# A two-layer cross-attention kernel with an MLP: the up product with weights as the moving operand, and a LayerNorm end shared between two engines

**Profiler page.** One profiled execution on the slowest core, in us unless ns is written; L12 is line 12 of the kernel. 1 busy time (PEld: TensorE's weight loads), 2 busy tenths in 40 slices (PEclk: granted clock), 3 DMA queues, 4 the chain that ended last, 5 costly groups with the idle time before them and its releaser, 6 DMA issues.

```text
span 227.2 us, 5526 instructions; the slowest of 8 cores (224.2 to 227.2 us)
## 1 busy us (share of the span) xinstructions
PE 211.4 (93%) x1410; PEld 188.7 (83%) x1410; DVE 170.8 (75%) x381; ACT 143.7 (63%) x302; POOL 144.3 (64%) x222
## 2 busy tenths in 40 slices
PE   6399997899789999999999899999999999999795
PEld 5299885698778999999998588998888999978595
DVE  2155666999999969688946978999999978795522
ACT  4347646568658667686846457588778765764261
POOL 1027759987968968656970994368998866083500
PEclk9859889999999999999999999999999999999999
DMA  4983998365473442437110047826632122000000
GB/s 97 303 261 117 241 197 314 127 199 216 123 251 114 144 162 97 170 113 229 50 50 0 0 136 202 259 81 155 155 131 95 15 82 87 10 0 0 3 0 23
DMA packets 9245, 28.44 MB, mean 125 GB/s; under 512 B 1152, under 2 KB 1920, under 8 KB 9216
## 3 DMA queue, kind: packets, MB, share of 16 engines
q1 hardware_dynamic: 9216, 28.10, 40.2%
HBM read 27.96 MB, written 0.13 MB: 124 GB/s over the span
## 4 chain that ended last, share of the span: by engine, by line
PE 78%; DVE 9%; issue 5%; DMA 3%; ACT 2%; SPq 1%; POOL 0%; DVEq 0%; ACTq 0%; POOLq 0%
PE cmix_ps L1020 18%; PE scores_ps L888 17%; PE g_ps L888 8%; PE x_ps L1031 7%; PE pT_ps L993 7%; PE q_bank L888 6%; PE pT_ps L888 4%; PE cmix_ps L888 4%; DMA raw_vo<-weights 3%; PE pT_ps L1001 1%; PE q_bank L914 1%; PE pT_ps L1193 1%; PE x_ps L888 1%; DVE cT_raw L685 1%; PE g_ps L1091 1%
## 5 line engine op out<-in xcount | busy, mean ns | idle before, releaser
L330 POOL TENSOR_TENSOR w_kq_parts<-raw_kq,w_kq_parts 128x256 fp32r<-128x256 f32 x72 | 51.1, 741 | 28.9 <-ACT w_kq_parts L437 28.9
L330 POOL TENSOR_TENSOR w_vo_parts<-raw_vo,w_vo_parts 128x256 fp32r<-128x256 f32 x72 | 54.1, 782 | 16.4 <-ACT w_vo_parts L437 16.4
L1020 PE MATMUL cmix_ps<-probsT,c_parts 128*128 128x256 f32 x384 | 49.8, 284 | 0.1
L1020 PEld LDWEIGHTS cmix_ps<-probsT,c_parts 128*128 128x128 f32 x384 | 47.5, 191 | 0.4 <-issue 0.3
L465 ACT ACTIVATE cT_raw<-scores_ps,softmax_stats 128x512 f32<-128x512 f32 x33 | 22.7, 689 | 10.9 <-DVE softmax_stats L672 9.9
L480 ACT ACTIVATE probsT<-pT_ps 128x512 fp32r<-128x512 f32 (+1 forms) x34 | 18.5, 585 | 12.2 <-PE pT_ps L993 12.0
L663 DVE TENSOR_REDUCE softmax_stats<-scores_ps 128x1 f32<-128x512 f32 x33 | 22.4, 680 | 1.7 <-PE scores_ps L888 1.5
L437 ACT ACTIVATE w_kq_parts<-raw_kq 128x1024 fp32r<-128x1024 f32 x18 | 19.1, 1063 | 4.8 <-DMA raw_kq<-weights 3.8
L694 DVE TENSOR_TENSOR probsT<-pT_ps,probsT 128x512 fp32r<-128x512 f32 (+1 forms) x34 | 21.3, 665 | 1.0 <-ACT probsT L480 0.2
L993 PE MATMUL pT_ps<-ident,cT_raw 128*128 128x128 f32 x132 | 19.4, 276 | 2.2 <-DVE cT_raw L685 0.9
L888 PE MATMUL scores_ps<-kS,qS 128*128 128x512 f32 x66 | 18.8, 405 | 1.3 <-ACT qS L446 1.3
(11 more groups left out here) (131 smaller groups left out, 423.7 us busy)
## 6 DMA issues: line engine op xcount, KB each, us to landing
raw_vo<-weights SPq DMA_DIRECT2D x19, 512.0 KB, 3.9
raw_kq<-weights SPq DMA_DIRECT2D x18, 512.0 KB, 5.5
pair_rows_sb<-pair_rows SPq DMA_DIRECT2D x16, 384.0 KB, 4.9
raw_kq<-weights SPq DMA_DIRECT2D x2, 256.0 KB, 4.5
cT_raw<-cT SPq DMA_DIRECT2D x1, 512.0 KB, 9.2
c_raw<-c_rows SPq DMA_DIRECT2D x1, 512.0 KB, 7.8
stage_bias<-stage_bias_rows SPq DMA_DIRECT2D x3, 128.0 KB, 5.4
xT_raw<-xT SPq DMA_DIRECT2D x1, 128.0 KB, 2.3
```

Of the source, the lines that this page charges most:

```text
L330: ins = nc.gpsimd.tensor_tensor(wS[half][:, s, LO, at], raw[half][:, n % RAW_SLOTS, at], wS[half][:, s, HI, at].bitcast(F32), ALU.subtract)
L1020: ins = nc.tensor.matmul(cmix_ps[:, j], cS[:, s, c, j * P:(j + 1) * P], probsT[:, part, c], start=(c == 0 and (part, s) == (HI, LO)), stop ...
```

**Timings so far.**

| | before |
|---|---|
| time, median of 3 runs | 228.53 us (228.19 to 229.76) |
| the profiled execution's own time | 228.71 us |
| its span, slowest core (all cores) | 227.2 us (224.2 to 227.2) |
| TensorE busy | 211.4 us, 93% of the span |
| VectorE, ScalarE, GpSimd busy | 75%, 63%, 64% |
| chain that ended last | TensorE 78%, VectorE 9%, issue 5%, DMA 3% |
| mean granted TensorE clock by core | 0.972 to 0.993 of full speed |

**Computes.**

```python
# x: (4, 256, 256), ctx: (4, 512, 256), D = 256, 16 heads of 128, F = 1024
x = x + alpha * softmax((x @ w_q.T) @ (ctx @ w_k.T).T / 16) @ (ctx @ w_v.T) @ w_o.T      # stage 0
for l in (1, 2):                                                                       # two layers
    h = layer_norm(x) * ln_scale + ln_offset
    q, k, v = (h @ wq + bq), (ctx @ wk + bk), (ctx @ wv + bv)       # split into 16 heads
    k, v = concat(k, bias_k), concat(v, bias_v)                     # one more key and value
    x = x + softmax(q @ k.T / sqrt(128)) @ v @ wo + bo
h = layer_norm(x) * ln_mlp_scale + ln_mlp_offset
out = x + gelu(h @ w_fc1 + b_fc1) @ w_fc2 + b_fc2
```

**Change tried.** The up product is turned around. The transposed `h` is now the stationary operand, and the weights move past it in four chunks of 256 features; the result stands with the query rows on the partitions. The bias of the up product can then no longer be added per partition: it is loaded as one row and put into the four PSUM banks by matmuls of a one-row `ones` against it, ahead of the last LayerNorm's transposes, and the up product accumulates on it. The GELU runs on chunks of 256 columns, TensorE transposes its result block by block, and the high and low parts are taken from the transposed result in PSUM. For every LayerNorm, ScalarE now writes the high parts of `h` straight from PSUM, with scale and offset in the same instruction, while VectorE makes the full values, one half each in turn; the transposes go to two PSUM banks. GpSimd waits, after its reciprocal root, until the normalized rows are written. The matmuls without a reader ahead of the last transposes go from nine to five. The up product no longer waits for the weights of the down product.

```diff
 
 
-START_FILL, QUERY_FILL, KEY_FILL = 8, 2, (2, 0, 4, 4, 0, 9, 0, 7)
+START_FILL, QUERY_FILL, KEY_FILL = 8, 2, (2, 0, 4, 4, 0, 5, 0, 7)
+
+
+UP_CHUNKS, UP_W = 4, F // 4
 
 
 BV, BIAS_V = 0, HEADS
 LAYER_COLS = 2 * HEADS
 LN_AT = LAYERS * LAYER_COLS
-FC1_AT = LN_AT + 3 * 2 * DC
-ALPHA_AT = FC1_AT + FC
+ALPHA_AT = LN_AT + 3 * 2 * DC
 VECS = ALPHA_AT + 1
...
     pair_row_dram = dram("pair_rows", [LAYERS * PAIRS, 3 * PW])
     row_dram = dram("stage_bias_rows", [LAYERS + 1, D])
+    up_bias_dram = dram("up_bias_row", [1, F])
     out_dram = dram("out", [QN, D], "ExternalOutput")
...
 
         bcast_ps, out_ps = pT_ps[:, 0], columns(pT_ps[:, 2:4])[:, 0:D]
-        lnT_ps = x_ps[:, 0]
+        lnT_ps = (x_ps[:, 0, 0], pT_ps[:, 0, 0])
         key_ps = (scores_ps[:, 0], scores_ps[:, 1], columns(g_ps[:]), q_bank[:], columns(cmix_ps[:]), columns(x_ps[:]))
         vo_ps = columns(cmix_ps[:]).rearrange("p (c d) -> p c d", d=D)
         cvo_ps = [bank.rearrange("p (c d) -> p c d", d=D) for bank in (columns(x_ps[:]), q_bank[:])]
-        up_banks = (scores_ps[:, 0], scores_ps[:, 1], columns(g_ps[:]), columns(cmix_ps[:]))
+        up_ps = [bank[:, 0:UP_W] for bank in (scores_ps[:, 0], scores_ps[:, 1], columns(g_ps[:]), columns(cmix_ps[:]))]
+        geluT_ps = [bank[:, 0:UP_W].rearrange("p (f q) -> p f q", q=QN) for bank in (columns(pT_ps[:, 0:2]), q_bank[:], columns(x_ps[:]), scores_ps[:, 0])]
 
...
         spread, mix_sum, v_add, mix_full = (c_raw[:, i * 2 * QN:(i + 1) * 2 * QN].rearrange("p (a q) -> p a q", a=2) for i in range(4))
         h_full = q_rows[:].rearrange("p (c q) -> p c q", c=DC)
-        gelu_full = c_raw[:].rearrange("p (f q) -> p f q", q=QN)
+        gelu_full = c_raw
+        up_bias = pair_rows[0:1].rearrange("p n r w -> p (n r w)")[:, 0:F]
         ident, ones = sb("ident", [P, P]), sb("ones", [P, P])
...
                 if n % PAIRS == PAIRS // 2:
                     load_stage_bias(layer_of(n)[0] + 1)
+                if n == UP_BLOCK - 3:
+                    sp.wait_ge(q_rows_ready, UP_BLOCK - 1)
+                    sp.wait_ge(products_ready, UP_BLOCK - 1)
+                    sp.dma_start(up_bias, up_bias_dram).then_inc(d_up_bias, 16)
             sp.wait_ge(result_ready, 1)
...
                 pool.wait_ge(var_ready, k + 1)
                 nc.gpsimd.tensor_tensor(rstd[:], var[:], minus_half[:], ALU.pow).then_inc(rstd_ready, 1)
+                pool.wait_ge(xn_ready, k + 1)
 
...
                 nc.scalar.activation(mixS[:, HI], mix_sum, ACT.Copy).then_inc(x_hi, 1)
 
+            def normalized_hi(k):
+                act.wait_ge(lnT_done, k + 1)
+                for c in range(DC):
+                    if c:
+                        act.wait_ge(h_full_ready, 2 * k + 1)
+                    nc.scalar.activation(hT[:, HI, c], lnT_ps[c], ACT.Identity, bias=ln_vec(k, 1, c), scale=ln_vec(k, 0, c)).then_inc(h_hi, 1)
+
             def context_outputs_hi(j):
...
             nc.scalar.activation(cS[:, HI].rearrange("p c d -> p (c d)"), c_raw[:], ACT.Copy).then_inc(c_in_hi, 1)
             keys_hi(0, 3)
+            keys_hi(0, 4)
+            normalized_hi(0)
             split_hi(5, 0)
-            keys_hi(0, 4)
             keys_hi(0, 5)
...
                 if l + 1 < LAYERS:
                     for k in range(5, 2 * KEY_PAIRS[l + 1] - 4):
+                        if k == 2 * KEY_PAIRS[l + 1] - 5:
+                            normalized_hi(l + 1)
                         keys_hi(l + 1, k)
                 else:
                     nc.scalar.activation(warm[:], ones[:, 0:1], ACT.Gelu)
-
-            for f in range(FC):
-                act.wait_ge(up_done, f + 1)
-                nc.scalar.activation(gelu_full[:, f], up_ps(f), ACT.Gelu, bias=vecs[:, FC1_AT + f:FC1_AT + f + 1]).then_inc(gelu_done, 1)
-                if f % 2:
-                    at = slice(f - 1, f + 1)
-                    act.wait_ge(gelu_done, f + 1)
-                    nc.scalar.activation(geluS[:, HI, at], gelu_full[:, at], ACT.Copy).then_inc(gelu_hi, 1)
+                    normalized_hi(LAYERS)
+
+            def gelu(i):
+                act.wait_ge(up_done, i + 1)
+                nc.scalar.activation(gelu_full[:, i * UP_W:(i + 1) * UP_W], up_ps[i], ACT.Gelu).then_inc(gelu_done, 1)
+
+            def geluT_hi(i):
+                act.wait_ge(geluT_done, i + 1)
+                nc.scalar.activation(geluS[:, HI, 2 * i:2 * i + 2], geluT_ps[i], ACT.Copy).then_inc(gelu_hi, 1)
+
+            gelu(0)
+            gelu(1)
+            geluT_hi(0)
+            gelu(2)
+            gelu(3)
+            geluT_hi(2)
+            geluT_hi(3)
 
...
                 keys_meanwhile(LN_KEYS)
                 dve.wait_ge(lnT_done, k + 1)
-                for c in range(DC):
-                    ins = nc.vector.tensor_scalar(h_full[:, c], lnT_ps[:, c], ln_vec(k, 0, c), ln_vec(k, 1, c), ALU.mult, ALU.add)
-                link(ins)
-                nc.vector.tensor_copy(hT[:, HI], h_full).then_inc(h_hi, 1)
-                dve.wait_ge(h_hi, k + 1)
+                for c in (1, 0):
+                    if c == 0:
+                        dve.wait_ge(h_hi, 2 * k + 1)
+                    nc.vector.tensor_scalar(h_full[:, c], lnT_ps[c], ln_vec(k, 0, c), ln_vec(k, 1, c), ALU.mult, ALU.add).then_inc(h_full_ready, 1)
+                dve.wait_ge(h_full_ready, 2 * k + 2)
+                dve.wait_ge(h_hi, 2 * k + 2)
                 nc.vector.tensor_tensor(hT[:, LO], h_full, hT[:, HI].bitcast(F32), ALU.subtract).then_inc(h_lo, 1)
...
                 layer_norm(l + 1)
 
-            for f in range(0, FC, 2):
-                at = slice(f, f + 2)
-                dve.wait_ge(gelu_hi, f // 2 + 1)
-                nc.vector.tensor_tensor(geluS[:, LO, at], gelu_full[:, at], geluS[:, HI, at].bitcast(F32), ALU.subtract).then_inc(gelu_lo, 1)
+            def geluT_lo(i):
+                at = slice(2 * i, 2 * i + 2)
+                nc.vector.tensor_tensor(geluS[:, LO, at], geluT_ps[i], geluS[:, HI, at].bitcast(F32), ALU.subtract).then_inc(gelu_lo, 1)
+
             add_stage_bias(LAYERS)
+            dve.wait_ge(gelu_hi, 1)
+            geluT_lo(0)
+            dve.wait_ge(geluT_done, 2)
+            link(nc.vector.tensor_copy(geluS[:, HI, 2:4], geluT_ps[1]))
+            geluT_lo(1)
+            for i in (2, 3):
+                dve.wait_ge(gelu_hi, i)
+                geluT_lo(i)
             dve.wait_ge(down_done, 1)
             nc.vector.tensor_tensor(result[:], out_ps, x[:], ALU.add).then_inc(result_ready, 1)
 
         @block.tensor
         def _(pe):
-            def product(out, terms, late=None, lo_ready=None):
+            def product(out, terms, late=None, lo_ready=None, begun=False):
 
...
                     if late is not None and parts[late] == LO and passes[i - 1][1][late] == HI:
                         lo_ready()
-                    ins = nc.tensor.matmul(out, lhsT(parts[0]), rhs(parts[1]), start=(i == 0), stop=(i == len(passes) - 1))
+                    ins = nc.tensor.matmul(out, lhsT(parts[0]), rhs(parts[1]), start=(i == 0 and not begun), stop=(i == len(passes) - 1))
                 return ins
...
                     if Q in KEY_BANKS[l]:
                         wait_bank_keys(l, Q)
-                    pe.wait_ge(h_hi, l + 1)
+                    pe.wait_ge(h_hi, 2 * l + 2)
                 product(q_ps, [(lambda s, c=c: hT[:, s, c], lambda s, c=c: w_part(n, s, WQ)[:, c]) for c in range(DC)],
...
                 pe.wait_ge(xn_ready, k + 1)
                 for c in range(DC):
-                    ins = nc.tensor.transpose(lnT_ps[:, c], xn[:, c * P:(c + 1) * P], ident[:])
+                    ins = nc.tensor.transpose(lnT_ps[c], xn[:, c * P:(c + 1) * P], ident[:])
                 ins.then_inc(lnT_done, 1)
+
+            def up_biases():
+                pe.wait_ge(d_up_bias, 16)
+                pe.wait_ge(c_lo, UP_BLOCK - 1)
+                for i in range(UP_CHUNKS):
+                    nc.tensor.matmul(up_ps[i], ones[0:1], up_bias[:, i * UP_W:(i + 1) * UP_W], start=True, stop=False)
 
...
                     keys(l + 1, k)
                 else:
-                    keep_clock(KEY_FILL[k], cT[:, HI, 0], G)
+                    keep_clock(KEY_FILL[k], cT[:, HI, 0], Q)
 
...
                 if l + 1 < LAYERS:
                     next_keys(l, 6)
+                else:
+                    up_biases()
                 ln_transposes(l + 1)
                 next_keys(l, 7)
 
 
-            for half in range(2):
-                pe.wait_ge(w_lo[half], DOWN_BLOCK)
-            pe.wait_ge(h_hi, LAYERS + 1)
-
-            def up_w(s, c, f):
-                half, at = divmod(c * F + f * P, HALF)
-                return wS[half][:, UP_BLOCK % SLOTS[half], s, at:at + P]
+            def up_w(s, c, i):
+                half, at = divmod(c * F + i * UP_W, HALF)
+                return wS[half][:, UP_BLOCK % SLOTS[half], s, at:at + UP_W]
 
             def down_w(s, f):
                 half, at = divmod(f * D, HALF)
```

(43 more changed lines are left out.)

**Effect.** Run time went down by 0.68%.

| | before | after |
|---|---|---|
| median of 20 runs each | 229.74 us (from 227.03) | 227.27 us (from 226.54) |
| ratio | | 0.9932, 95% interval 0.9907 to 0.9958 |
| profiled execution: span of the slowest core | 227.2 us | 225.8 us |
| *tail* of the eight cores | 13.43 to 13.45 us | 11.84 to 11.87 us on six, 13.10 and 13.11 us on cores 1 and 4 |
| *second layer's stretch*, median of the cores | 87.2 us | 87.5 us |

A forecast was written before the change was run, and what follows sets the result against it. TensorE, busy for 93% of the span, was taken to bound the kernel. From 228.5 us, savings of 1.4 (turned product), 0.3 (normalized rows) and 0.1 (second layer) gave about 226.7 us, range 225.6 to 227.9.

The forecast's parts named there:

- the second layer: Second layer: parts of h come earlier, but GpSimd's splits start later and keys wait for its block; 0.1 us saved.
- the bias matmuls: Ahead of the last transposes: must fit in about 1.8 us of replaced fills and idle TensorE, 0.45 us each.
- Turned product: Between the seven fills and the down product: 4.3 us in place of 5.73, a saving of 1.4 us.
- Normalized rows without GpSimd beside them: Last LayerNorm: with GpSimd held back, normalized rows take about 0.4 us instead of 0.74, a saving of 0.3 us.
- The chance of a slower kernel: One-row float32 bias matmuls take 1.2 us each, 3 us fall on the chain, 229.7 us; slower by over 1%: 0.06.
- the first layer: First layer: the change was counted as saving nothing there.

**Why the prediction was right in its direction and missed two terms.**

The main cause of the 0.68% is the turned up product. With it alone the stretch from the start of the last LayerNorm's statistics to the addition of the result, the tail, went from 13.44 to 12.21 us on cores with full clock; with the LayerNorm part alone (and the up product waiting for its own weights only) it went to 13.07 us; with both it is 11.85 us. So 1.23 of 1.60 us are the turned product's. The kernel took 227.27 us where 226.7 us were forecast, inside 225.6 to 227.9; the forecast gave most of its weight to a change within 1%, and 0.68% is within it but clear of the noise. Two terms of the sum were wrong: the second layer, where 0.1 us less became 0.25 us more, and the bias matmuls, whose effect on the clock was put at nothing. That the time of the slowest core fell by 1.6 us all the same, just what the tail gains, is in part luck: the interval allows 1.0 to 2.1 us, and the span of the mean core fell by only 0.8 us.

- *Turned product, forecast 1.4 us.* It counted 24 matmuls of 256 columns at 0.72 us for six, 0.88 us for eight transposes and 0.55 us for the wait at the turn: 4.3 us from the end of the fills (matmuls whose results nobody reads) to the down product, in place of 5.73. Measured 4.39 us on a core at full clock, and 4.49 us with the turned product alone, so 1.24 to 1.34 us less. Right: half as many matmuls, each twice as wide, cost less, since 48 matmuls of 128 columns took 0.67 us for six, nearly as much as six of 256 (0.72 us). Six of the 48, from the chain of waits of the kernel before (start us, us, engine, tile, line, count):

```profile
217.61 0.67 PE g_ps L888 x6
```

- *Normalized rows without GpSimd beside them, forecast 0.3 us.* Measured 0.41 instead of 0.74 us, and the LayerNorm part alone is worth 0.37 us of the tail. Right in size; in the changed kernel the transposes of these rows start only 0.22 us earlier (2.43 instead of 2.65 us after the start of the statistics), since TensorE is through with the bias matmuls only then, and the rest comes behind the fills. The Trainium skill, SBUF — State Buffer, section "Who interferes with whom", says that VectorE in its two-port modes and GpSimd block each other for a whole instruction; the trace agrees (0.74 us with GpSimd's split beside it, 0.41 us without), though no row shows in which mode VectorE ran.
- *Second layer, forecast 0.1 us less: wrong.* The step saw that GpSimd's later splits would hold up the keys, and took this to cancel the earlier parts of h with a little to spare. The stretch between the second and third LayerNorm grew from 87.2 to 87.5 us. With GpSimd made to wait for the normalized rows only at the last LayerNorm it was 86.8 us: the rest of the LayerNorm part gives 0.45 us and GpSimd's new wait takes 0.7 us. The mechanism was seen and its size missed, for GpSimd's own work paces this stretch: its first products with the biases start 7.20 us after the start of the statistics before, 7.44 us in the changed kernel and 6.73 us without the wait. Nor does the wait end the collision: the low parts of h, a subtraction of two tiles, took 0.81 us with the held-back split now beside them and 0.47 us without the wait, and TensorE waited 0.28 us for them.
- *The bias matmuls, forecast to fit in 1.8 us: their price on the clock was put at nothing.* In length they came close, 1.92 us on the chain of waits, which lets the transposes start 0.1 us later than with a bias from 128 rows. The risk was sought in their length, and lay in their single row. Behind them the granted clock fell to 0.50 for about 3.4 us on two of eight cores of the profiled execution; the seven fills behind them took 2.65 instead of 1.62 us on one of these, and the tail 13.1 instead of 11.85 us. With the same bias put in by matmuls of 128 rows no core fell; with three more one-row matmuls in place of the five fills seven of eight did. That is 1.26 us on a core that is hit, four fifths of what the change gains there.

How these add up can be checked on the spans of single cores over 19 executions of the changed kernel, 13 of before and 8 with the 128-row bias. It is a rough check, since the runs were not all on one chip and occasion (the median of before was 229.74 us beside the 19 executions, and 228.51 us beside the 8). A mean clock over a core's span is 1.00, or 0.985 with the slow stretch that many cores have near the start (0.50 from about 10 to 16 us); other values (0.97, 0.977, 0.992) mean some 3.4 us more at half clock somewhere, which can be near the start too. They stand on 75 of 152 spans of the changed kernel, 15 of 104 of before and 5 of 64 with the 128-row bias. With an excess of 75/152 - 15/104 = 0.35 the sum is -1.60 + 0.25 + 0.35 x 1.26 = -0.9 us; measured are 224.3 - 225.1 = -0.8 us for the mean core. With 128 rows the sum is -1.60 + 0.25 - 0.07 x 1.26 = -1.4 us, and 223.8 - 225.1 = -1.3 us were measured. That is an estimate by levels of the mean clock: of four such cores in the profiled execution only two fell in the tail, the other two near 62 us. In 15 of the 19 executions the slowest core was one of them. That the 128-row bias makes the kernel as a whole faster than the change is not shown: its ratio to before was 0.9933 (0.9897 to 0.9969), the change's 0.9932.

The chance of a slower kernel was rested on bias matmuls of 1.2 us each. No such price occurred: they took about half a microsecond each. What the change does to the first layer, forecast as nothing, stays open, since that stretch differs between cores by more than a microsecond in every run.

**What to carry to other kernels.**

When a product has few rows, compare both ways of placing its operands by the measured time of one matmul at each width: here six matmuls of 128 columns cost 0.67 us and six of 256 columns 0.72 us, and the turn paid although it added eight transposes and a wait. A matmul of one row cost as much here as one of 128 rows (0.43 us for 256 float32 columns), and behind a run of them the clock could fall, on two of eight cores after 1.9 us of them and on seven after 3.0 us; with all 128 rows in the same matmuls none fell. A wait that keeps two engines apart should be put only where the chain needs it: here GpSimd's wait cut the normalized rows at the end of the kernel from 0.74 to 0.41 us and cost 0.7 us in its middle.

**What the runs showed of the hardware.**

The granted clock of TensorE fell from 2.4 to 1.2 GHz although the profile shows TensorE busy for 2.00 of 2.00 us in the stretch ahead of the fall and in it; what it did before it fell was five 512-column fills, 1.9 us of one-row matmuls, two transposes and, of the seven fills behind them, the first on one core and the first four on the other. Zero, two and seven of eight cores fell with 128-row, one-row and more one-row matmuls; one of eight fell with the one-row matmuls of the changed kernel and GpSimd's wait at the last LayerNorm only, and six of eight where TensorE also stood idle for 0.2 us between the bias matmuls and later transposes (the turned product alone, with normalized rows of 0.74 us). One-row matmuls are not the only way: with the LayerNorm part alone, which has none, three of eight cores fell 1.6 to 2.0 us after TensorE had stood idle for 1.26 us, which made their tail 4.8 us longer (18.95 to 18.99 instead of 14.19 us), and none fell once that idle time was gone. The Trainium skill, TensorE: Matmul & The Clock Gate, Part 1, says that a block beside TensorE gates its clock between these two levels by its recent activity; in the tail the trace agrees on the two levels, 0.50 and 1.00, and shows besides that work of one row can end at the lower one.

In the profiled execution of before, the granted clock was neither of these early in the first layer: it stood at 0.81 from about 26 to 32 us on all eight cores and to 40 us on four, and in that of the changed kernel it did not. The two spans, 227.2 and 225.8 us, therefore do not show the change alone.

The Trainium skill, TensorE: Matmul & The Clock Gate, section "Why this matters for your kernels", says that a matmul over 32 rows takes the same time as one over 128. The runs agree, and down to one row: 0.43 us for a float32 matmul of 256 columns from one row and from 128 rows.
